# GpSimd gathers expert results without multiplying them, VectorE multiplies and adds them in one operation, and the batches are parted 24, 24, 16

## The chip, the cores and the metric

The kernel runs on one core of a Trainium2 chip. The metric is the device time of one execution in microseconds (us). Three executions of the kernel before took 1029.94, 1032.27 and 1031.87 us, so its median is 1031.87 us. Everything below is read from one further execution under the hardware profiler, which took 1028.74 us; its trace spans 1026.7 us from the first to the last instruction.

## The reference

64 batches of 128 tokens with 128 features go through cross attention to 77 context rows and then through a feed-forward layer with eight experts of which each token uses two, and a ninth that all tokens share:

```python
x = x + xattn(layernorm(x), ctx_768, w_q, w_kv, w_out, b_out)     # 16 heads of 64
x2 = layernorm(x)
logits = x2 @ router_w.T
_, idx = top_k(softmax(logits), 2)
gate[token, idx] = logits[token, idx]                             # 0 for the other experts
for e in range(8):
    h = silu(x2 @ w1[e].T) * (x2 @ w3[e].T)                       # 176 hidden
    moe_out = moe_out + gate[:, e:e + 1] * (h @ w2[e].T)
moe_out = moe_out + (silu(x2 @ sw1.T) * (x2 @ sw3.T)) @ sw2.T     # the shared expert
x = x + moe_out
```

## The kernel before, in words

The program has two stages. In the attention stage, slots `t` of about 10 us each, one batch per slot goes through scores, softmax, values and projection. While later batches do that, the tokens of finished batches are sorted by expert: GpSimd **scatters** each batch's rows with two indirect DMAs (L508, one for each choice of a token) into a table `xs` in device memory. The batches are parted, `PART = [16, 24, 24]`, and each part has a table of its own, so that the experts can begin with the first part while the last one is still being attended to.

In the expert stage TensorE runs a loop over **pieces** `n` of 512 rows. The pieces 0 to 43 are **routed**: 12 for the first part, 16 for the second, 16 for the third. SyncE loads a piece's rows from the table at an address that it reads from a small table (L405), TensorE turns them (`rows_turn`), multiplies them with two slices of the up weights (`up_C`, `up_A`, `up_B`) at addresses that it, too, loads into registers (`pieces`), and two pieces later with the down weights (`down`). ScalarE applies silu and copies the result to `ysb`, VectorE forms the products (`turned`, `hidden_C`, `hidden_A`), and SyncE stores the result `y` to a table `ys` in device memory (L417). The last 16 pieces, 44 to 59, are **shared**: four batches each through the ninth expert, whose result VectorE adds straight to `X` (`shared_add`, L1145). Two more turns of the loop hold only the last two `down`.

When all results of a part are stored, GpSimd fetches them back in the order of the tokens. A **set** `u` is four batches for one of the two choices: four indirect DMAs, here called **gathers** (L624), one for each batch, 128 rows of 128 numbers each, into one of eight buffers `Yr`. There are 32 sets and 128 gathers. For the sets 0 to 23 (`GATED = 24`) GpSimd multiplies each gathered batch by its gate (L634), two sets behind the gathers, so that a gather and a product alternate; VectorE then adds the set with one operation over 512 columns (L1154). For the sets 24 to 31 GpSimd only gathers, and VectorE multiplies and adds in one operation for each batch (L1160, 128 columns, four of them in a set).

Three things set the order. The gathers of a part wait for the stores of all its pieces and for the token table `pos_y`. A set's gathers wait until VectorE has added the set eight before it, whose buffer they take (`e_add`). And VectorE's program is in one fixed order: set `u` is added in turn `add_at[u]` of the piece loop, which is worked out from `SET_PACE`, the number of pieces between two sets, and `SET_AGE`:

```python
for u in range(2 * NS):
    ready = first_of(batch_part(u // 2 * GB) + 1) + LAG + 2
    free = max(free, ready) + SET_PACE
    add_at.append(int(free) + SET_AGE)
```

VectorE adds a set ahead of `hidden_C` of the same turn, so a set that has come late holds VectorE, and then TensorE. SyncE stores four batches of the output (L424) when their shared result and both their sets are in `X`.

Of the kernel before, what the change touches and what calls it, by code (L numbers as in the profile page):

```python
# [5 lines left out]
NB, NQ, D = 64, 128, 128  # L6
# [3 lines left out]
GB = 4  # L10
# [17 lines left out]

CB = 8
NCH = NB // CB  # L30
PART = [16, 24, 24]
NP = len(PART)
GRAN = 256
PGRAN = [2 * (-(-(2 * NQ * n // GRAN + E - 1) // 2)) for n in PART]
CAP = max(PART) * NQ + GRAN
XROWS = E * CAP + E * GRAN
NTHR = max(PART) * NQ // GRAN
RING = 16
# [11 lines left out]
NS = NB // GB  # L50
# [15 lines left out]
def program(nc, x_d, ctx_d, wq_d, wk_d, wv_d, wo_d, bo_d, rw_d, w1_d, w3_d, w2_d,  # L66
# [3 lines left out]
    ACT, ALU, AX = mybir.ActivationFunctionType, mybir.AluOpType, mybir.AxisListType  # L70
    ds = bass.ds
    stack = ExitStack()
    with stack:  # L73
        def sb(name, shape, dt=F):
            return stack.enter_context(nc.sbuf_tensor(name, shape, dt))
# [4 lines left out]
        def sem(name):  # L80
            return stack.enter_context(nc.semaphore(name))
# [5 lines left out]
        X = sb("X", [128, NB, D])  # L87
# [55 lines left out]
        best = sb("best", [128, NCH, 2 * CB])  # L143
# [6 lines left out]
        with ExitStack() as phase_a:  # L150
            def early(name, shape, dt=F):
# [13 lines left out]
        YR = 8  # L165
# [11 lines left out]
        ctx_raw = ctx_raw_t[0:DC, :]  # L177
        TABF = 256 + max(PART) * 2 * E
        tabf = ctx_raw_t[:, 0:TABF]
        Yr = ctx_raw_t[:, TABF:TABF + YR * NT].rearrange("p (r n) -> p r n", r=YR)  # L180
# [23 lines left out]
                 "a_G a_Vhi a_exp a_PThi a_Ohi a_xT a_cg a_cv a_x2h p_cv "  # L204
                 "d_max d_sub d_Vlo d_rec d_On d_PTlo d_res d_bn d_aggr d_cg d_tab d_step d_gate d_posy "
                 "p_ve p_rstd p_xb p_xln p_x2f p_x2lo p_lg p_M p_pos p_step p_Olo "
                 "d_pick p_base p_gate p_cg "
                 "f_T e_T f_C f_A f_B f_y e_hC e_hA e_X e_add g_sC g_sA g_y "
                 "xg0 xg1 xg2 xg3 xg4 xg5 st_y0 st_y1 st_y2").split()
        names += [f"sc{k}_{r}" for k in range(2) for r in range(SCR)] + [f"xp{r}" for r in range(4)] + [f"ga{r}" for r in range(YR)]  # L210
        s = {n: sem(n) for n in names}

        FIRST, LAST = -GB, NB + 1
        P_END = [sum(PART[:p + 1]) // CB - 1 for p in range(NP)]
        P_START = [0] + [c + 1 for c in P_END[:-1]]
# [12 lines left out]
        def wait(eng, name, value):  # L228
            if value > 0:
                eng.wait_ge(s[name], value)  # L230
# [45 lines left out]
        def gathered(eng, u):  # L276
            wait(eng, f"ga{u % YR}", 16 * GB * (u // YR + 1))

        def shared_at(q):
            return NR + ORDER.index(q) + LAG + 1  # L280
# [4 lines left out]
        def first_of(p):  # L285
            return sum(ROUTED[:p])

        def batch_part(b):
            return sum(b >= sum(PART[:p + 1]) for p in range(NP - 1))
# [20 lines left out]
        def rows_loaded(eng, n):  # L310
            eng.wait_ge(s[f"xg{n % XG}"], sum(32 if m < NR else 16 for m in range(n % XG, n + 1, XG)))

        SET_PACE, SET_AGE = 1.65, 5
        GATED = 24
        add_at, free = [], 0.0
        for u in range(2 * NS):
            ready = first_of(batch_part(u // 2 * GB) + 1) + LAG + 2
# [140 lines left out]
        def _(pool):  # L458
# [44 lines left out]
            def index(of, b, k):  # L503
                col = k * CB + b % CB
                return bass.IndirectOffsetOnAxis(ap=of[:, b // CB, col:col + 1], axis=0)
# [116 lines left out]
            def gather(u, i):  # L622
                b, k = u // 2 * GB + i, u % 2
                pool.indirect_dma_start(out=Yr[:, u % YR, i * D:(i + 1) * D], out_offset=None, in_=ys_d[batch_part(b)][:, :],  # L624
                                        in_offset=index(pos_y, b, k)).then_inc(s[f"ga{u % YR}"], 16)

            def gate_row(u, i):
                b, k = u // 2 * GB + i, u % 2
                if i == 0:
                    gathered(pool, u)  # L630
                    pool.wait_ge(s["d_gate"], b // CB + 1)
                col = k * CB + b % CB
                rows = Yr[:, u % YR, i * D:(i + 1) * D]
                pool.tensor_tensor(rows, rows, best[:, b // CB, col:col + 1].broadcast_to([128, D]),  # L634
                                   ALU.mult).then_inc(s["p_gate"], 1)

            for t in range(LAST + 1, TAIL + 1):
                slot(t)
            pool.wait_ge(s["w2_done"], 1)
            GATE_AGE = 2  # L640
            for u in range(2 * NS + GATE_AGE):
                if u < 2 * NS:
                    p = batch_part(u // 2 * GB)
                    if u // 2 * GB == sum(PART[:p]) and u % 2 == 0:
                        for r in range(3):
                            pool.wait_ge(s[f"st_y{r}"], 16 * len(range(r, first_of(p + 1), 3)))
                        pool.wait_ge(s["d_posy"], p + 1)
                    wait(pool, "e_add", u - YR + 1)
                    if 0 < u < GATE_AGE:
                        gathered(pool, u - 1)  # L650
                for i in range(GB):
                    if u < 2 * NS:
                        gather(u, i)
                    if 0 <= u - GATE_AGE < GATED:
                        gate_row(u - GATE_AGE, i)

        @block.scalar
        def _(act):
# [162 lines left out]
        def _(dve):  # L821
# [316 lines left out]
            def X4(q):  # L1138
                return X[:, q * GB:(q + 1) * GB, :].rearrange("p b n -> p (b n)")
# [7 lines left out]
            def add_gathered(u):  # L1147
                q = u // 2
                if add_at[u] >= shared_at(q):
                    wait(dve, "e_X", ORDER.index(q) + 1)  # L1150
                wait(dve, "e_add", u)
                if u < GATED:
                    wait(dve, "p_gate", GB * (u + 1))
                    last = dve.tensor_tensor(X4(q), X4(q), Yr[:, u % YR, :], ALU.add)  # L1154
                else:
                    gathered(dve, u)
                    dve.wait_ge(s["d_gate"], q * GB // CB + 1)  # L1157
                    for i in range(GB):
                        b, col = q * GB + i, u % 2 * CB + (q * GB + i) % CB
                        last = dve.scalar_tensor_tensor(X[:, b, :], Yr[:, u % YR, i * D:(i + 1) * D], best[:, b // CB, col:col + 1],  # L1160
                                                        X[:, b, :], ALU.mult, ALU.add)
                last.then_inc(s["e_add"], 1)

            residual(LAST - 1)
# [1 line left out]
            for n in range(max(NI + LAG + 2, n_end)):  # L1166
                if n + 1 < NR:
                    turned(n + 1)
                if n == 1:
                    moments(LAST + 1)  # L1170
                if on(n - LAG - 1, NR, NI):
                    shared_add(n - LAG - 1 - NR)
                for u in range(2 * NS):
                    if add_at[u] == n:
                        add_gathered(u)
                if n < NI:
                    hidden_C(n)
                    hidden_A(n)
                if LAST + n <= TAIL:
                    slot(LAST + n)  # L1180
                if n == 0:
                    residual(LAST)
# [332 lines left out]
```

## Time and profile before

| what | before |
|---|---|
| median of three executions | 1031.87 us |
| the profiled execution itself | 1028.74 us |
| its span in the trace | 1026.7 us |
| mean granted TensorE clock | 0.975 |
| TensorE matmul, busy | 948.4 us (92%) |
| VectorE, busy | 820.7 us (80%) |
| GpSimd, busy | 743.8 us (72%) |
| ScalarE, busy | 636.1 us (62%) |
| GpSimd's 128 gathers, mean of one | 0.996 us |
| GpSimd's 96 products, mean of one | 0.427 us |

The profile is one execution on the core. PE is TensorE, DVE VectorE, ACT ScalarE, POOL GpSimd, SP SyncE, whose rows are the moments at which it issues DMAs. A row of a timeline gives its start in us from the start of the span, its duration in us, engine, line, operation, the tile written and those read, and how many instructions the row merges; a bracket at its end gives the idle time ahead of it and what ended that. The duration of a GpSimd DMA row is the time that GpSimd takes to make the transfer's descriptors, not the transfer. The starts of matmuls are recorded, their ends are modelled. The granted clock is 1.00 at 2.4 GHz and 0.50 at 1.2 GHz. Of the 1026.7 us, the attention stage takes some 700.

### The profile page before, as it was taken

What the parts mean: (1) busy time and instruction counts of PE and PEld (TensorE: products, weight loads), DVE (VectorE), ACT (ScalarE), POOL (GpSimd) and SP (SyncE); (2) the same over time, 40 slices, a digit from 0 to 9 for tenths busy, and PEclk for the clock granted to TensorE, in tenths of its full rate; (3) what the DMA queues carried; (4) which work ended last, traced back from release to release, by engine and by line L of the source; (5) the groups of instructions that cost most, each with busy time, mean ns of one, the idle gap of its engine ahead of it and who ended that gap; (6) DMA issues with size and microseconds to landing.
All of it is one profiled execution on the core that took longest, in us unless ns stands there. A gap on an engine that the chain in (4) does not pass through costs nothing. (4 is left out here: it accounts for less than half of the span.)

```text
span 1026.7 us, 29059 instructions
## 1 busy us (share of the span) xinstructions
PE 948.4 (92%) x9838; PEld 787.9 (77%) x9838; DVE 820.7 (80%) x1912; ACT 636.1 (62%) x1354; POOL 743.8 (72%) x1107
## 2 busy tenths in 40 slices
PE   7999999999999999999999999986988789989981
PEld 6688878787888878787878888765987679878761
DVE  5999989999989999999999999995644346455755
ACT  4777778877877777777877777654333234334320
POOL 4355655878789788788888878868655840888884
PEclk9999999999999999999999999998999899999995
DMA  9223353324343432423343333444455454559533
GB/s 267 56 56 81 76 146 90 75 65 102 93 91 70 69 76 61 84 58 79 76 101 74 72 72 67 91 111 97 138 175 149 116 150 132 153 147 174 132 98 128
DMA packets 224893, 106.55 MB, mean 104 GB/s; under 512 B 160704, under 2 KB 215520, under 8 KB 224000
## 3 DMA queue, kind: packets, MB, share of 16 engines
q1 hardware_dynamic: 216560, 87.91, 36.7%
q0 software_dynamic: 8192, 16.79, 6.0%
q8 instruction: 84, 1.38, 0.6%
q14 instruction: 57, 0.47, 0.2%
HBM read 38.59 MB, written 34.60 MB: 71 GB/s over the span
## 5 line engine op out<-in xcount | busy, mean ns | idle before, releaser
L558 POOL TENSOR_TENSOR O_lo<-O,O_hi 128x512 f16<-128x512 f32 x128 | 146.8, 1167 | 114.8 <-ACT O_hi L738 114.3
L1070 DVE TENSOR_TENSOR pt_lo<-Q,pt_hi 77x512 f16<-77x512 f32 x256 | 169.1, 682 | 26.8 <-ACT pt_hi L730 25.4
L624 POOL DMA_INDIRECT ctx_raw<-ys,pos_y x128 | 127.5, 996 | 67.0 <-DMA ys<-ysb 37.1
L730 ACT ACTIVATE pt_hi<-Q 77x512 f16<-77x512 f32 x256 | 150.6, 591 | 28.5 <-PE Q L1331 22.0
L508 POOL DMA_INDIRECT xs<-x2cat,pos x128 | 131.6, 1028 | 45.7 <-issue 43.2
L1331 PE MATMUL Q<-ident,P 128*77 128x128 f32 x1024 | 152.9, 279 | 9.4 <-DVE pt_lo L1070 8.3
L706 ACT ACTIVATE v_hi<-W,sc 77x512 f16<-77x512 f32 x128 | 87.8, 687 | 116.2 <-PE W L1197 115.7
L1265 PE MATMUL S<-G,xTm 128*128 128x462 f32 (+1 forms) x384 | 144.5, 511 | 0.4 <-ACT G L720 0.4
L1331 PEld LDWEIGHTS Q<-ident,P 128*77 128x77 f32 x1024 | 116.3, 148 | 15.4 <-issue 11.7
L1265 PEld LDWEIGHTS S<-G,xTm 128*128 128x128 f32 x384 | 70.0, 191 | 52.3 <-issue 43.3
L1029 DVE TENSOR_REDUCE top<-S 128x6 f32<-128x462 f32 (+1 forms) x192 | 107.4, 575 | 1.6 <-PE S L1265 1.2
L720 ACT ACTIVATE G<-W 128x308 f32<-128x308 f32 x252 | 105.1, 417 | 1.4 <-PE W L1197 1.4
L1321 PE MATMUL S<-v_hi,pt_hi 96*128 96x65 f16 x1024 | 103.4, 196 | 2.3 <-issue 1.5
L1039 DVE TENSOR_TENSOR P<-S,top 128x462 f32<-128x462 f32 (+1 forms) x192 | 105.0, 574 | 0.0
L1322 PE MATMUL S<-v_lo,pt_hi 96*128 96x65 f16 x1024 | 102.9, 193 | 0.0
L1323 PE MATMUL S<-v_hi,pt_lo 96*128 96x65 f16 x1024 | 102.5, 193 | 0.0
L1321 PEld LDWEIGHTS S<-v_hi,pt_hi 96*128 96x128 f16 x1024 | 94.5, 97 | 10.0 <-issue 2.4
L1195 PE MATMUL W<-cg_hi,a_hi 96*128 96x308 f32 x252 | 96.9, 384 | 1.6 <-DVE X L907 1.6
L713 ACT ACTIVATE P<-P 128x462 f32<-128x462 f32 (+1 forms) x192 | 96.4, 535 | 0.8 <-DVE P L1039 0.7
L1323 PEld LDWEIGHTS S<-v_hi,pt_lo 96*128 96x128 f16 x1024 | 95.8, 97 | 0.0
L1322 PEld LDWEIGHTS S<-v_lo,pt_hi 96*128 96x128 f16 x1024 | 95.7, 99 | 0.0
L1208 PE MATMUL W<-wo_hi,OT_hi 128*128 128x128 f16 x512 | 90.6, 222 | 1.0 <-DMA OT_lo<-O_lo 1.0
(270 smaller groups left out, 2877.5 us busy)
## 6 DMA issues: line engine op xcount, KB each, us to landing
ys<-ysb SPq DMA_DIRECT2D x44, 256.0 KB
xg_early<-xs SPq DMA_DIRECT2D x60, 128.0 KB
xp<-x2cat SPq DMA_DIRECT2D x64, 64.0 KB, 1.6
y_out<-X SPq DMA_DIRECT2D x16, 256.0 KB
xg_late<-xs SPq DMA_DIRECT2D x28, 128.0 KB
xs<-zero_in SPq DMA_DIRECT2D x24, 128.0 KB, 2.7
X<-x_in SPq DMA_DIRECT2D x9, 256.0 KB, 2.7
xs<-x2cat,pos POOLq DMA_INDIRECT x128, 2.2
```

Source lines behind the costliest of these rows:

```text
L508: pool.indirect_dma_start(out=xs_d[batch_part(b)][:, :], out_offset=index(pos, b, k), in_=x2cat[:, b % RING, :], in_offset=None).then_inc( ...
L558: pool.tensor_tensor(O_lo[:, half_], O[:, (t + 1) % 2, half_], O_hi[:, half_], ALU.subtract).then_inc(s["p_Olo"], 1)
L624: pool.indirect_dma_start(out=Yr[:, u % YR, i * D:(i + 1) * D], out_offset=None, in_=ys_d[batch_part(b)][:, :], in_offset=index(pos_y, b, ...
L720: act.activation(G[:, half_ * GB:half_ * GB + GB, 4 * j + k, :], g_bank(t, k).rearrange("p (b n) -> p b n", b=GB), ACT.Copy).then_inc(s["a ...
L730: act.activation(pt_hi[0:NK, j % 2, c * 512:(c + 1) * 512], QB[q_bank(j, c)][0:NK, :], ACT.Copy).then_inc(s["a_PThi"], 1)
L1029: dve.tensor_reduce(top[:, j % 2, lo:hi], SB[p][:, 0:(hi - lo) * NK].rearrange("p (h k) -> p h k", k=NK), AX.X, ALU.max).then_inc(s["d_max ...
L1070: dve.tensor_tensor(pt_lo[0:NK, j % 2, c * 512:(c + 1) * 512], QB[q_bank(j, c)][0:NK, :], pt_hi[0:NK, j % 2, c * 512:(c + 1) * 512], ALU.s ...
L1265: pe.matmul(SB[p][:, 0:(hi - lo) * NK], xTm[:, j % 2, 0:NQ], G_flat[:, ds((half_ * GB + j) * HK + lo * NK, (hi - lo) * NK)], start=True, s ...
L1321: pe.matmul(out, ph, v_hi[:, b, h, :], start=True, stop=False)
L1322: pe.matmul(out, ph, v_lo[:, b, h, :], start=False, stop=False)
L1323: last = pe.matmul(out, pl, v_hi[:, b, h, :], start=False, stop=True)
L1331: last = pe.transpose(QB[q_bank(j, c)][0:NK, i * NQ:(i + 1) * NQ], P[:, j % 2, h * NK:(h + 1) * NK], ident[:, :])
```

## The change

GpSimd's products are gone: it only gathers, in all 32 sets. VectorE multiplies by the gate and adds in one operation for each batch in all sets, waiting for the set's DMAs itself. The parts become 24, 24 and 16 batches, so that the routed pieces are 16, 16 and 12; the tables of the parts are computed in later slots, the shared pieces begin with the batches of the new third part, and `SET_PACE` falls from 1.65 to 1.3. With these, `add_at` runs from 26 to 66 where it ran from 22 to 76.

```diff
-PART = [16, 24, 24]
+PART = [24, 24, 16]
...
-        SET_PACE, SET_AGE = 1.65, 5
-        GATED = 24
+        SET_PACE, SET_AGE = 1.3, 5
...
-            def gate_row(u, i):
-                b, k = u // 2 * GB + i, u % 2
-                if i == 0:
-                    gathered(pool, u)
-                    pool.wait_ge(s["d_gate"], b // CB + 1)
-                col = k * CB + b % CB
-                rows = Yr[:, u % YR, i * D:(i + 1) * D]
-                pool.tensor_tensor(rows, rows, best[:, b // CB, col:col + 1].broadcast_to([128, D]),
-                                   ALU.mult).then_inc(s["p_gate"], 1)
...
-            GATE_AGE = 2
-            for u in range(2 * NS + GATE_AGE):
-                if u < 2 * NS:
...
-                    if 0 < u < GATE_AGE:
-                        gathered(pool, u - 1)
+            for u in range(2 * NS):
+                p = batch_part(u // 2 * GB)
+                if u // 2 * GB == sum(PART[:p]) and u % 2 == 0:
+                    for r in range(3):
+                        pool.wait_ge(s[f"st_y{r}"], 16 * len(range(r, first_of(p + 1), 3)))
+                    pool.wait_ge(s["d_posy"], p + 1)
+                wait(pool, "e_add", u - YR + 1)
                 for i in range(GB):
-                    if u < 2 * NS:
-                        gather(u, i)
-                    if 0 <= u - GATE_AGE < GATED:
-                        gate_row(u - GATE_AGE, i)
+                    gather(u, i)
...
-                if u < GATED:
-                    wait(dve, "p_gate", GB * (u + 1))
-                    last = dve.tensor_tensor(X4(q), X4(q), Yr[:, u % YR, :], ALU.add)
-                else:
-                    gathered(dve, u)
...
+                gathered(dve, u)
+                dve.wait_ge(s["d_gate"], q * GB // CB + 1)
+                for i in range(GB):
+                    b, col = q * GB + i, u % 2 * CB + (q * GB + i) % CB
+                    last = dve.scalar_tensor_tensor(X[:, b, :], Yr[:, u % YR, i * D:(i + 1) * D], best[:, b // CB, col:col + 1],
+                                                    X[:, b, :], ALU.mult, ALU.add)
```

GpSimd, where the second part's gathers begin, before (`ctx_raw` is the memory of the buffers `Yr`, `ga` the semaphore of a buffer's gathers, `st_y` that of the stores of `y`):

```order
L624 DMA ctx_raw<-ys,pos_y 128x128 [waits d_posy,st_y2,e_add,st_y1,st_y0]
L634 TENSOR_TENSOR ctx_raw<-ctx_raw,best 128x128 [waits d_gate,ga6]
L624 DMA ctx_raw<-ys,pos_y 128x128
L634 TENSOR_TENSOR ctx_raw<-ctx_raw,best 128x128
L624 DMA ctx_raw<-ys,pos_y 128x128 [waits e_add]
```

The same place in the changed kernel, whose lines are numbered one lower here:

```order
L623 DMA ctx_raw<-ys,pos_y 128x128 [waits d_posy,st_y2,e_add,st_y1,st_y0]
L623 DMA ctx_raw<-ys,pos_y 128x128 x3
L623 DMA ctx_raw<-ys,pos_y 128x128 [waits e_add]
```

Between the four gathers of a set nothing stands any more, and between two sets only the wait for VectorE's add of the set eight before.

VectorE, two turns of the routed loop in which a set is added, before (`xT` is the copy of the turned rows, `hC` and `hA` the hidden products):

```order
L1120 COPY xT<-Q0 128x1024 [waits f_B,f_T]
L1154 TENSOR_TENSOR X<-X,ctx_raw 128x512 [waits p_gate,e_add]
L1128 SCALAR_TENSOR_TENSOR hC<-W1,fs,siluC 48x512 [waits f_y,g_sC,f_C]
L1135 SCALAR_TENSOR_TENSOR hA<-S2,fs,siluA 128x512 [waits f_y,g_sA,f_B]
```

And now:

```order
L1102 COPY xT<-Q0 128x1024 [waits f_B,f_T]
L1138 SCALAR_TENSOR_TENSOR X<-ctx_raw,best,X 128x128 [waits d_gate,ga1,e_add]
L1138 SCALAR_TENSOR_TENSOR X<-ctx_raw,best,X 128x128 x3
L1110 SCALAR_TENSOR_TENSOR hC<-W1,fs,siluC 48x512 [waits f_y,g_sC,f_C]
L1117 SCALAR_TENSOR_TENSOR hA<-W0,fs,siluA 128x512 [waits f_y,g_sA,f_B]
```

One operation over 512 columns has become four over 128, ahead of the same `hC`, and the wait is for the DMAs of the set and not for GpSimd's products.

VectorE, the end of its program, before: behind the last shared adds stand nine sets, the first of them with GpSimd's product in it.

```order
L1145 SCALAR_TENSOR_TENSOR X<-Q1,fs,X 128x512 [waits e_add,f_y]
L1154 TENSOR_TENSOR X<-X,ctx_raw 128x512 [waits p_gate,e_add,e_X]
L1160 SCALAR_TENSOR_TENSOR X<-ctx_raw,best,X 128x128 [waits ga0,d_gate,e_add,e_X]
L1160 SCALAR_TENSOR_TENSOR X<-ctx_raw,best,X 128x128 x3
L1160 SCALAR_TENSOR_TENSOR X<-ctx_raw,best,X 128x128 [waits ga1,d_gate,e_add,e_X]
```

And now, where behind the last shared add four sets stand (the last is cut):

```order
L1127 SCALAR_TENSOR_TENSOR X<-Q1,fs,X 128x512 [waits e_add,f_y]
L1138 SCALAR_TENSOR_TENSOR X<-ctx_raw,best,X 128x128 [waits ga4,d_gate,e_add,e_X]
L1138 SCALAR_TENSOR_TENSOR X<-ctx_raw,best,X 128x128 x3
L1138 SCALAR_TENSOR_TENSOR X<-ctx_raw,best,X 128x128 [waits ga5,d_gate,e_add,e_X]
L1138 SCALAR_TENSOR_TENSOR X<-ctx_raw,best,X 128x128 x3
L1138 SCALAR_TENSOR_TENSOR X<-ctx_raw,best,X 128x128 [waits ga6,d_gate,e_add,e_X]
```

## Rows read from the trace of the kernel before

**Rows 1.** The chain of waits that ended last, its end: start, us, what.

```profile
1018.31 1.14 DVE X L1160 x4
...
1023.70 0.53 DVE X L1160 x2
```

**Rows 2.** Timeline of GpSimd from its first gather to its last.

```profile
784.20 0.99 POOL L624 DMA_INDIRECT ctx_raw<-ys,pos_y  x1 [0.30 <-issue]
...
797.35 0.98 POOL L624 DMA_INDIRECT ctx_raw<-ys,pos_y  x1 [0.16 <-issue]
798.36 0.41 POOL L634 TENSOR_TENSOR ctx_raw<-ctx_raw,best 128x128 f32<-128x128 f32 x1
798.92 0.98 POOL L624 DMA_INDIRECT ctx_raw<-ys,pos_y  x1 [0.16 <-issue]
...
870.46 0.98 POOL L624 DMA_INDIRECT ctx_raw<-ys,pos_y  x1 [36.95 <-DMA ys<-ysb]
...
987.21 0.98 POOL L624 DMA_INDIRECT ctx_raw<-ys,pos_y  x1 [0.16 <-issue]
...
1001.01 0.95 POOL L624 DMA_INDIRECT ctx_raw<-ys,pos_y  x1 [0.31 <-issue]
1006.02 0.95 POOL L624 DMA_INDIRECT ctx_raw<-ys,pos_y  x1 [4.06 <-DVE X L1154]
...
1020.31 0.94 POOL L624 DMA_INDIRECT ctx_raw<-ys,pos_y  x1 [0.30 <-issue]
```

**Rows 3.** Timeline of SyncE's queue: the stores of y(12), y(21), y(27) and y(43).

```profile
782.31 0.37 SPq L417 DMA_DIRECT2D ys<-ysb  x1
...
842.62 0.37 SPq L417 DMA_DIRECT2D ys<-ysb  x1
...
867.80 0.37 SPq L417 DMA_DIRECT2D ys<-ysb  x1
...
942.82 0.36 SPq L417 DMA_DIRECT2D ys<-ysb  x1
```

**Rows 4.** Timeline of ScalarE: the silu of two shared pieces, six pieces apart.

```profile
965.20 0.68 ACT L798 ACTIVATE siluC<-W,fs 48x512 f32<-48x512 f32 x1 [2.20 <-PE W L1197]
...
987.56 0.68 ACT L798 ACTIVATE siluC<-W,fs 48x512 f32<-48x512 f32 x1 [2.39 <-PE W L1197]
```

**Rows 5.** Timeline of TensorE: a slow stretch, the last full pieces, the last product.

```profile
798.04 0.27 PE L1439 MATMUL Q<-w,hA 128*128 x1 [0.74 <-issue]
798.77 0.27 PE L1440 MATMUL Q<-w,hC 128*128 x1 [0.46 <-issue]
...
986.71 0.38 PE L1195 MATMUL W<-xg_late,wC_hi 128*128 128x512 f16 x1
...
1005.25 0.77 PE L1439 MATMUL Q<-w,hA 128*128 128x128 f32 x2 [9.14 <-DVE X L1145]
...
1008.37 0.63 PE L1440 MATMUL Q<-w,hC 128*128 128x128 f32 x2
```

**Rows 6.** Stretches: us, busy PE, PEld, DVE, ACT, POOL, PEclk, DMA share, GB/s.

```profile
797.00:804.00 7.00, 3.01 (x12) 1.81 (x10) 0.15 (x1) 0.60 (x1) 6.12 (x10) 0.82 0.44 122
804.00:810.00 6.00, 5.33 (x29) 3.87 (x29) 2.51 (x4) 1.44 (x3) 5.40 (x8) 0.50 0.12 33
...
854.00:870.00 16.00, 16.00 (x163) 15.18 (x163) 9.83 (x14) 7.76 (x12) 0.00 (x0) 1.00 0.46 131
```

**Rows 7.** Stretches of the shared pieces, same columns.

```profile
955.00:970.00 15.00, 15.00 (x102) 11.07 (x101) 10.93 (x16) 5.50 (x9) 13.40 (x19) 1.00 0.54 111
...
997.00:1004.00 7.00, 0.00 (x0) 0.00 (x0) 0.00 (x0) 0.00 (x0) 3.78 (x4) 0.68 0.18 47
```

**Rows 8.** Timeline of VectorE: an add of 512 columns, a held shared add, 24 fused adds.

```profile
941.34 0.68 DVE L1154 TENSOR_TENSOR X<-X,ctx_raw 128x512 f32<-128x512 f32 x1
...
1004.40 0.75 DVE L1145 SCALAR_TENSOR_TENSOR X<-Q,fs,X 128x512 f32<-128x512 f32 x1 [8.49 <-remote]
...
1010.48 7.29 DVE L1160 SCALAR_TENSOR_TENSOR X<-ctx_raw,best,X 128x128 f32<-128x128 f32 x24
```

**Rows 9.** Timeline of GpSimd: gathers that start beside the adds of rows 8.

```profile
941.42 1.46 POOL L624 DMA_INDIRECT ctx_raw<-ys,pos_y  x1 [0.16 <-issue]
...
1011.52 0.94 POOL L624 DMA_INDIRECT ctx_raw<-ys,pos_y  x1 [0.30 <-issue]
```

More of the change, by code:

```diff
@@ L206, in program @@
                  "p_ve p_rstd p_xb p_xln p_x2f p_x2lo p_lg p_M p_pos p_step p_Olo "
-                 "d_pick p_base p_gate p_cg "
+                 "d_pick p_base p_cg "
                  "f_T e_T f_C f_A f_B f_y e_hC e_hA e_X e_add g_sC g_sA g_y "
@@ L639, in _ @@
             pool.wait_ge(s["w2_done"], 1)
-            GATE_AGE = 2
-            for u in range(2 * NS + GATE_AGE):
-                if u < 2 * NS:
[L643 to L648, printed above, removed]
-                    if 0 < u < GATE_AGE:
-                        gathered(pool, u - 1)
+            for u in range(2 * NS):
[5 more added lines that the diff above has]
+                wait(pool, "e_add", u - YR + 1)
                 for i in range(GB):
-                    if u < 2 * NS:
-                        gather(u, i)
-                    if 0 <= u - GATE_AGE < GATED:
-                        gate_row(u - GATE_AGE, i)
+                    gather(u, i)
         @block.scalar
@@ L1151, in add_gathered @@
                 wait(dve, "e_add", u)
-                if u < GATED:
-                    wait(dve, "p_gate", GB * (u + 1))
-                    last = dve.tensor_tensor(X4(q), X4(q), Yr[:, u % YR, :], ALU.add)
-                else:
-                    gathered(dve, u)
[L1157 to L1161, printed above, removed]
+                gathered(dve, u)
[4 more added lines that the diff above has]
+                                                    X[:, b, :], ALU.mult, ALU.add)
                 last.then_inc(s["e_add"], 1)
```

## The prediction

> **What bounds the kernel now.** I read the chain of waits from its end. It ends in VectorE's fused adds of the last sets, the last at 1023.70, and 2.5 us of output store behind it [rows 1]. Those adds follow GpSimd, so the second view is GpSimd's timeline [rows 2]. From 870.46 to its last gather at 1020.31 it hardly stops; its one long pause is 4.06 us for an add of VectorE at 1006.02. A gather with a product takes 1.57 us from start to start (797.35 to 798.92), one alone 1.25 (eleven steps, 987.21 to 1001.01). So the end is GpSimd's. TensorE's last product stands 17.7 us before the end, at 1008.37 + 0.63 = 1009.0 [rows 5], so GpSimd's gain is at most some 10 us unless TensorE comes earlier too.
>
> Hence the third question: what sets TensorE's pace. A routed piece with no gather beside it takes 4.20 us (six from y(21) to y(27), 842.62 to 867.80 [rows 3]), with TensorE busy for all of a stretch of 16 us at full clock [rows 6]. A shared piece takes 3.73 us (six, 965.20 to 987.56 [rows 4]), TensorE again busy all the time [rows 7]. In turn n of the loop piece n goes up and piece n-2 down, so y(12), stored at 782.31, ends turn 14. Behind it stand 29 routed turns, 16 shared turns and two last downs. One of these took 1005.25 to 1009.0, 3.75 us, at half clock, so I take 1.9 each at full clock. 782.31 - 0.66 (from product to store, an estimate) + 29 x 4.20 + 16 x 3.73 + 3.8 = 967.0. TensorE ends at 1009.0: **42 us are lost in the stretch where GpSimd gathers**, 116 gathers up to there, 0.36 us for each. Split at the stores [rows 3] and by GpSimd's gathers in between:
>
> - y(12) to y(27), 15 turns, 32 gathers, the first 9 without products: 85.49 us instead of 63.0. 22.5 lost, 0.70 a gather.
> - y(27) to y(43), 14 routed and 2 shared turns, 45 gathers, all with products: 75.02 instead of 66.3. 8.8 lost, 0.19 a gather.
> - y(43) to 986.71, twelve shared turns, 27 gathers with products: nothing lost.
> - 986.71 to the end of TensorE, 12 gathers without products: 22.3 us instead of 7.5 + 3.8. 11.0 lost, 0.92 a gather.
>
> Gathers close behind one another thus cost TensorE most. In such a stretch its instructions come 0.73 us apart (798.04, 798.77) and it is busy 3.01 of 7 us [rows 5, 6]; behind that the granted clock is 0.50, the 1.2 GHz level, for 6 us [rows 6]. At 997 to 1004 TensorE, VectorE and ScalarE all stand still while GpSimd gathers [rows 7]; VectorE goes on at 1004.40 after 8.49 us [rows 8], 2.4 us after the last of the 12 gathers ended. The rows don't name what is held, so I price it per gather. In the sum a product's pause counts as what spaces the gathers.
>
> **The change, part by part.**
>
> *96 products leave GpSimd.* 0.41 us and a gap each; a set costs it 5.0 us instead of 6.28 (four times 1.25 or 1.57). This takes the bound off GpSimd: 32 sets come to 160 us.
>
> *96 fused adds replace 24 plain ones on VectorE.* 24 fused adds take 7.29 us, 1.21 a set, the plain add 0.68 [rows 8]: 0.5 us more in each of 24 turns. VectorE is busy 9.83 of 16 us undisturbed in routed turns [rows 6] and 10.93 of 15 in shared ones with their adds in them [rows 7], so a turn has some 1.0 to 1.6 us free: nothing on the path. Without that cover it is 24 x 0.5 = 12 us.
>
> *The parts.* 44 routed pieces stay. The first gather now waits for y(15) rather than y(11): 782.31 + 3 x 4.20 = 794.9, and the 2.66 us that lie between the store of y(27) and the gather at 870.46 [rows 2, 3] make it **797.6** instead of 784.20. The third part's stores still end with y(43). The 36.95 us that GpSimd waited for y(27) [rows 2] go, since the first part now feeds 12 sets. The later tables I cost at nothing, since the last attention slots and the first pieces cover them; if one is late, SyncE's loads of rows and then TensorE wait.
>
> *`SET_PACE` 1.3.* Eight buffers take the first 32 gathers at once; from then on a set's gathers wait for the add eight sets earlier, one in 1.3 turns. Undisturbed that is 5.5 us in routed turns and 4.85 in shared ones, beside GpSimd's own 5.0. Where a gather costs TensorE 0.19, a turn takes 4.20 + 3.08 x 0.19 = 4.78 and a set 6.2 us: 1.56 from gather to gather in the mean, what the products make it today. So the ring of buffers can pace the gathers as the products did, though as four and a pause.
>
> *The sum.* What a gather costs in the new pattern no row shows; the rows give it from 0 (shared turns, with products) to 0.92 (the last 12). I price by the nearest stretch. The first 32, unpaced: 0.70, as the first 32 now, 22.4 us. The next 56, sets 8 to 21, mostly beside routed turns and paced by the ring: 0.19, 10.6 us. The last 40, beside shared turns: a turn would be too short for the ring to pace anything (4.85 below 5.0), and only turns longer by 1.1 us make a set 6.28 us; half of that, 0.18 a gather, 7.2 us. Together 40.2, about what is lost now: TensorE ends at 967.0 + 40.2 = 1007.2. Behind it the last shared add, 0.75, four sets at 1.21 and the store, 2.5: 8.1 us. The last set's gathers need the add of turn 56, five turns before TensorE's end, so they are in by then. **Span 1015.3.** The profiled execution took 2.0 us more than its span of 1026.7, and the median of the runs is 3.1 above that execution: 5.2 in all, so 1020.5, stated as **1020 us**, 1.1% faster. The gain is the tail: 17.7 us behind TensorE shrink to 8.1. With 15 us less or 18 more of loss the forecast's own range is 1005 to 1038.
>
> **The rivals.**
>
> *Slower: gathers in close order hold TensorE all along.* For it: the two stretches with gathers 1.25 us apart cost most, 0.92 and 0.70 a gather, and the products that spaced the other 84 are removed; in a burst of four the spacing is 1.25 again. Against it: the last 12 ran 8.9 us before TensorE stopped at 996.1 (1005.25 less its idle 9.14 [rows 5]), so bursts of 5 us with a pause may pass, and a held TensorE holds VectorE's adds, which holds the gathers. At 0.70 for all 128: 89.6 lost, TensorE ends at 1056.6, span 1064.7, time 1070. It decides from the point where the new loss eats the shorter tail: (1026.7 - 8.1 - 967.0) / 128 = 0.40 a gather.
>
> *Faster by more: the ring paces at today's price everywhere.* 88 x 0.19 beside routed turns, none in the shared ones: 16.7 lost, TensorE ends at 983.7, span 991.8, time 997. For it: those two stretches are the rows' plainest prices. Against it: the first 32 come with nothing to pace them.
>
> *Faster still: gathers cost TensorE nothing*, and the 42 us are something that the earlier pieces share. Then 967.0 + 8.1 + 5.2 = 980. Against it stands the stretch at 997 to 1004, where all three engines wait with a DMA share of 0.18 and only gathers run [rows 7]. The Trainium skill, page "SBUF — State Buffer", section "Who interferes with whom", says that DMA never contends with a compute engine and that TensorE and ScalarE wait on nobody; by that rule the time would be this rival's, and this trace speaks against it with 11.0 us lost beside 12 gathers.
>
> *VectorE's adds hold GpSimd.* A plain add stretched the gather that started beside it from 0.98 to 1.46 us [rows 8, 9]. If every gather meets a fused add that does the same, a set takes 4 x (1.25 + 0.48) = 6.9 us, and 32 sets from 797.6 end at 1019; 2.4 to land, 1.2 to add and 2.5 to store make a span of 1025, a time of 1030; if two gathers in a set meet one, 6.0, and GpSimd is done by 989, a time of 1000. I take 1015. Against it: beside 24 fused adds at 1010.48 gathers kept to 0.94 [rows 8, 9]. The same section of the Trainium skill says that a VectorE instruction with two inputs in SBUF contends with a GpSimd instruction that reads SBUF, which would also count against these adds; the trace agrees for the plain add (1.46) and not for the fused ones (0.94).
>
> **How the numbers follow.** Forecast 0.45; slower rival 0.28; faster 0.20; VectorE holding GpSimd 0.05; gathers for nothing 0.02. The range reaches from 992, a little under the faster rival, to 1066, into the slower one, and leaves out its upper part, the 980 and both ends' tails. A measurement of this kernel can tell about 0.2%, 2 us. The forecast's own range lies mostly under 1030: of its 0.45 I count 0.29 as faster, 0.07 within 0.2%, 0.09 slower. With 0.20 + 0.05 + 0.02 faster and 0.28 slower: faster 0.56, same 0.07, slower 0.37.
>
> **What the new profile would show.** First gather near 798, then 32 at 1.25 us with TensorE at half pace and clocks of 0.50 between; from there GpSimd's waits on VectorE's adds, a set each 6 to 6.5 us; stores of y about 4.8 us apart up to y(43); TensorE's last product near 1007; four sets behind it in 5 us. The sum is wrong if the stores lie 6 us or more apart after the first 32 gathers (the slower rival) or at 4.2 to 4.4 (the faster ones); if gathers take 1.4 us or more, VectorE holds GpSimd; if the last sets wait for gathers after TensorE's end, GpSimd is still the bound.

## The result and the profile after

The changed kernel takes **1085.23 us** (median of nine executions, 1077.73 to 1088.93), the kernel before beside it 1029.72: a ratio of 1.053, 95% interval 1.0505 to 1.0556. It is slower; 1020 us and faster were forecast, and the range ended at 1066. The execution under the profiler took 1088.68 us, its span is 1086.9.

The page of the changed kernel: busy times, and the group of the 128 gathers (count, busy us, mean ns of one, idle time ahead of them, what ended most of it).

```profile
PE 970.0 (89%) x9838; PEld 796.9 (73%) x9838; DVE 828.1 (76%) x1984; ACT 633.9 (58%) x1354; POOL 694.9 (64%) x1011
...
L623 POOL DMA_INDIRECT ctx_raw<-ys,pos_y x128 | 121.2, 947 | 156.0 <-DVE X L1138 92.0
```

GpSimd has 49 us less to do and is no longer the bound: ahead of its gathers it waits 92 us for VectorE's adds. The timeline of GpSimd in the changed kernel, beside [rows 2]:

```profile
797.56 0.98 POOL L623 DMA_INDIRECT ctx_raw<-ys,pos_y  x1 [12.62 <-DMA ys<-ysb]
...
836.30 0.94 POOL L623 DMA_INDIRECT ctx_raw<-ys,pos_y  x1 [0.30 <-issue]
870.02 0.94 POOL L623 DMA_INDIRECT ctx_raw<-ys,pos_y  x1 [32.78 <-DVE X L1138]
...
961.71 0.94 POOL L623 DMA_INDIRECT ctx_raw<-ys,pos_y  x1 [3.13 <-DVE X L1138]
...
979.00 0.94 POOL L623 DMA_INDIRECT ctx_raw<-ys,pos_y  x1 [7.55 <-DVE X L1138]
...
1023.70 0.94 POOL L623 DMA_INDIRECT ctx_raw<-ys,pos_y  x1 [5.84 <-DVE X L1138]
...
1037.58 0.94 POOL L623 DMA_INDIRECT ctx_raw<-ys,pos_y  x1 [0.30 <-issue]
1043.20 0.94 POOL L623 DMA_INDIRECT ctx_raw<-ys,pos_y  x1 [4.68 <-DVE X L1138]
```

The first 32 gathers run from 797.56 to 837.24, 1.25 us apart. SyncE's stores of y(16), y(17) and y(43) in the changed kernel, beside [rows 3]:

```profile
798.70 0.37 SPq L416 DMA_DIRECT2D ys<-ysb  x1
839.17 0.37 SPq L416 DMA_DIRECT2D ys<-ysb  x1
...
1000.48 0.36 SPq L416 DMA_DIRECT2D ys<-ysb  x1
```

Between y(16) and y(17) lie 40.47 us, where an undisturbed piece takes 4.20. That is the length of the burst: the store of y(17) comes 1.9 us after its last gather. The stretches of the changed kernel (columns as in [rows 6]):

```profile
810.00:820.00 10.00, 2.61 (x7) 0.66 (x7) 0.00 (x0) 0.00 (x0) 7.55 (x8) 0.50 0.20 52
820.00:830.00 10.00, 1.49 (x4) 0.78 (x4) 0.00 (x0) 0.00 (x0) 7.55 (x8) 0.50 0.20 52
...
838.00:846.00 8.00, 3.63 (x21) 3.71 (x22) 2.55 (x5) 2.45 (x4) 0.00 (x0) 0.50 0.25 72
846.00:870.00 24.00, 24.00 (x230) 22.31 (x229) 13.44 (x23) 11.06 (x17) 0.00 (x0) 0.96 0.52 147
```

Beside the burst TensorE makes 11 products in 20 us at a granted clock of 0.50 (1.2 GHz), VectorE and ScalarE none, with the DMA engines 20% busy. When GpSimd waits, TensorE needs some 6 us more (it is busy 3.63 of the 8 us from 838) and is then busy all the time. Who is late shows in two timelines of the changed kernel. TensorE, the last down product of y(17), and the pace later:

```profile
801.85 0.39 PE L1418 MATMUL Q<-w,hC 128*128 x2
...
826.65 0.37 PE L1417 MATMUL W<-w,hA 128*128 x1 [2.44 <-issue]
829.44 0.37 PE L1417 MATMUL W<-w,hA 128*128 x1 [2.42 <-issue]
```

ScalarE, which copies that result:

```profile
838.55 0.60 ACT L791 ACTIVATE ysb<-Q 128x512 f32<-128x512 f32 x1 [34.52 <-remote]
```

The product is on record at 801.85 and, by its modelled end, was over by 802.24, and TensorE went on to the next ones; ScalarE, which copies it, goes on at 838.55, 1.3 us after the burst, released by a signal that the trace calls "remote". So what comes late is the *signal* of TensorE's product, as far as the trace shows (a product that itself ended late would look the same), and from 819 on TensorE itself comes down to one product in 2.1 to 2.8 us.

The end of the changed kernel on VectorE, the last shared add and four sets:

```profile
1078.88 0.75 DVE L1127 SCALAR_TENSOR_TENSOR X<-Q,fs,X 128x512 f32<-128x512 f32 x1
1079.54 4.82 DVE L1138 SCALAR_TENSOR_TENSOR X<-ctx_raw,best,X 128x128 f32<-128x128 f32 x16
```

TensorE's last product ends at 1078.8, and 8.1 us stand behind it. Undisturbed it would end 25 routed turns, 16 shared turns and two downs after y(16): 798.70 - 0.66 + 105.0 + 59.7 + 3.8 = 966.5. **112 us are lost**: 36.3 by the first 32 gathers (1.13 each), 53.0 from y(17) to y(43) by 63 gathers (0.84 each: 161.31 instead of 24 x 4.20 + 2 x 3.73), 23 behind y(43).

### The profile page after: what moved, and what is told of

Read it like the earlier page. It is cut to its first block and busy times, and to the rows that moved or that the text cites. A ratio compares the mean times of both kernels' runs of the same rounds, so it can differ in the third digit from the quotient of the medians.

```text
span 1086.9 us, 29010 instructions
## 1 busy us (share of the span) xinstructions
PE 970.0 (89%) x9838; PEld 796.9 (73%) x9838; DVE 828.1 (76%) x1984; ACT 633.9 (58%) x1354; POOL 694.9 (64%) x1011
## 5 line engine op out<-in xcount | busy, mean ns | idle before, releaser
L623 POOL DMA_INDIRECT ctx_raw<-ys,pos_y x128 | 121.2, 947 | 156.0 <-DVE X L1138 92.0
L1102 DVE COPY xT<-Q 128x1024 f16<-128x1024 f16 x44 | 30.4, 691 | 112.2 <-remote 44.2
L780 ACT ACTIVATE siluC<-W,fs 48x512 f32<-48x512 f32 x60 | 40.8, 680 | 100.6 <-PE W L1175 48.9
```

## The experiments

Three theories stood at first: A, gathers without pauses between them hold TensorE; B, the new parts do it; C, VectorE's fused adds do it. To compare kernels I take the stretch from y(16) to y(43), 25 routed and 2 shared turns: undisturbed 112.5 us.

**Products alone (e2) and parts alone (e3).**

```
 e2 (kernel before):  -GATED = 24               +GATED = 0
 e3 (kernel before):  -PART = [16, 24, 24]      +PART = [24, 24, 16]
```

> The kernel before with GATED = 0 alone: parts, SET_PACE and tables are kept. Theory A: slower than 1055, since all 128 gathers come without pauses. Theory B (the parts): within 1 per cent of the kernel before, 1020 to 1040. Theory C (VectorE's fused adds): slower too, but with TensorE losing time in turns where sets are added and not where gathers run.

> The kernel before with the parts 24, 24, 16 alone: the products on GpSimd, GATED = 24 and SET_PACE = 1.65 are kept. Theory A: no slower than 1045, perhaps faster by up to 15 us because GpSimd's wait of 37 us goes. Theory B (the parts): above 1060.

e2: 1078.62 us, ratio 1.0565 (1.0515 to 1.0614). e3: 1016.91 us, ratio 0.9956 (0.9936 to 0.9975). Moving the products away from GpSimd is the whole loss; the parts are a small gain. Theory B falls. As `GATED = 0` also gives VectorE its fused adds in all sets, e2 doesn't part theory A from theory C; e4b does.

**No gathers at all (e4b).** GpSimd clears the eight buffers once, so the routed results are missing from this kernel's output.

```
-                for i in range(GB):
-                    gather(u, i)
+                if u < YR:
+                    pool.memset(Yr[:, u, :], 0.0).then_inc(s[f"ga{u}"], 16 * GB)
...
-                gathered(dve, u)
+                gathered(dve, min(u, u % YR))
```

> The changed kernel with its 128 gathers left out: GpSimd clears the eight buffers once, and VectorE makes the same fused adds of them. Theory A: TensorE's path is what the undisturbed pieces gave, it ends near 967 and the time is 970 to 985. Theory C (VectorE's fused adds hold TensorE): above 1010, with the stores of y more than 4.5 us apart from turn 26 on.

976.12 us, ratio 0.9499 (0.9445 to 0.9553). TensorE's last product and the stores of y(16) and y(43), without gathers:

```profile
965.70 0.39 PE L1418 MATMUL Q<-w,hC 128*128 128x128 f32 x2
```

```profile
799.03 0.37 SPq L416 DMA_DIRECT2D ys<-ysb  x1
...
911.00 0.36 SPq L416 DMA_DIRECT2D ys<-ysb  x1
```

111.97 us, nothing lost, with all 128 fused adds in place. Theory C falls. The kernel before was not run without gathers; that its 42 us are the gathers' too is argued from TensorE's end, 966.1 here and 967.0 by the prediction's sum. The product and the copy that lay 36 us apart in the changed kernel follow each other at once here (TensorE, then ScalarE):

```profile
802.19 0.39 PE L1418 MATMUL Q<-w,hC 128*128 x2
```

```profile
802.61 0.60 ACT L791 ACTIVATE ysb<-Q 128x512 f32<-128x512 f32 x1 [1.75 <-PE Q L1418]
```

**A pause behind each gather (e1b, e6, e10).** A product that nobody reads, of 128, 32 or 256 columns, follows each gather of the changed kernel:

```
+            def space(cols=128):
+                spaces[0] += 1
+                pool.wait_ge(s["spaced"], spaces[0])
+                pool.tensor_tensor(gap[:, 0:cols], gap[:, 256 - cols:256], best[:, 0, 0:1].broadcast_to([128, cols]),
+                                   ALU.mult).then_inc(s["spaced"], 1)
...
                     gather(u, i)
+                    space()             # e6: space(32), e10: space(256)
```

> The changed kernel with a useless GpSimd product of 128 columns behind each gather, from the first on. Theory A (gathers without pauses hold TensorE's signals; spaced by 1.57 us from a clean start they hold nothing): TensorE loses less than 10 us in all, and GpSimd is the bound: 797.6 + 128 x 1.57 = 998.6, with 6 us behind it a span near 1005 and 1000 to 1020 by the clock of the runs. Theory A0 (each spaced gather costs TensorE 0.2 to 0.4 us all the same, as the prediction priced it): 1020 to 1040. Theories B (the parts) and C (VectorE's fused adds): above 1070, as the changed kernel.

> The changed kernel with a useless product of 32 columns instead of 128 behind each gather, some 1.45 us from gather to gather. Theory A does not say where between a pitch of 1.25 (backlog) and 1.57 (none) the point lies: below 1010 if this pause suffices, above 1050 if it doesn't. Theory A0 (a price for each gather that falls evenly with the pitch): 1030 to 1060.

> The changed kernel with a useless product of 256 columns behind each gather, a pitch of some 1.9 us. GpSimd alone needs 797.6 + 128 x 1.9 = 1041, so the time is 1040 to 1055. What it tells is TensorE's path: at a pitch of 1.57 its pieces beside gathers took 6.0 us instead of 4.2; if the loss falls on steeply with the pitch, as it did from 1.41 to 1.57, they take 4.2 to 4.5 here, if slowly, 5 us and more.

e1b: 1019.25 us, ratio 0.991 (0.9884 to 0.9936): **more work on GpSimd makes the changed kernel faster, by some 64 us by the two ratios (1.053 and 0.991).** e6: 1072.9, ratio 1.0426 (1.0371 to 1.0481). e10: 1031.57 in one execution. The pitch and the stores of e1b (GpSimd, then SyncE at y(16) and y(43)):

```profile
809.94 0.98 POOL L623 DMA_INDIRECT ctx_raw<-ys,pos_y  x1 [0.16 <-issue]
810.95 0.41 POOL L635 TENSOR_TENSOR a_gap<-a_gap,best 128x128 f32<-128x128 f32 x1
811.52 0.98 POOL L623 DMA_INDIRECT ctx_raw<-ys,pos_y  x1 [0.16 <-issue]
```

```profile
799.00 0.37 SPq L416 DMA_DIRECT2D ys<-ysb  x1
...
940.58 0.36 SPq L416 DMA_DIRECT2D ys<-ysb  x1
```

And of e10:

```profile
850.97 0.98 POOL L623 DMA_INDIRECT ctx_raw<-ys,pos_y  x1 [0.16 <-issue]
851.97 0.62 POOL L635 TENSOR_TENSOR a_gap<-a_gap,best 128x256 f32<-128x256 f32 x1
852.75 0.98 POOL L623 DMA_INDIRECT ctx_raw<-ys,pos_y  x1 [0.16 <-issue]
```

```profile
797.09 0.37 SPq L416 DMA_DIRECT2D ys<-ysb  x1
...
913.50 0.36 SPq L416 DMA_DIRECT2D ys<-ysb  x1
```

At a pitch (the time from one gather's start to the next) of 1.57 us the stretch takes 141.58 us, 29.1 lost beside 82 gathers; at 1.78, 116.41, 3.9 lost beside 65. Theories B and C, above 1070, fall with e1b. Between A and A0 it lies at the edge: its 1019.25 us are within A's 1000 to 1020, but A's "less than 10" was wrong by three times, and 0.35 a gather is A0's price of 0.2 to 0.4; 1.57 from a clean start is not enough beside routed turns. Behind y(43) e1b loses 0.4, so beside shared turns it is. A0 falls with e6, above its 1060, where the loss doesn't go down evenly with the pitch. E10's time is below the 1040 to 1055 expected, as its pitch is 1.78 and not 1.9; its stores lie 4.3 us apart in the mean, as the steep fall would have it. It loses 23 us behind y(43) for another reason: there VectorE waits for sets that GpSimd, now too slow, brings late.

**All gathers of the old scheme spaced (e5).** The parts 24, 24, 16, products on GpSimd, and `space()` behind the 40 gathers that have no product.

```
                     if 0 <= u - GATE_AGE < GATED:
                         gate_row(u - GATE_AGE, i)
+                    elif u < 2 * NS:
+                        space()
```

> The kernel before with the parts 24, 24, 16, and with a useless product behind those 40 gathers that have none: the first eight and the last 32. Theory A: the backlog that the first eight gathers begin, and that the products behind them do not clear, never arises; TensorE loses 22 us less at the start and 11 less at the end, GpSimd is the bound, 1000 to 1012, 1 to 2 per cent below the run with the parts alone. Theory A0 (a price for each gather): GpSimd has 13 us more to do and TensorE wins 10 at most, within 1 per cent of the run with the parts alone.

1019.17 us, ratio 0.9897 (0.984 to 0.9954), beside 0.9956 (0.9936 to 0.9975) with the parts alone: the intervals overlap, so the gain is not settled. From y(16) to y(43) 132.2 us, 19.7 lost instead of 26.4. A's 1 to 2 per cent did not come; A0's 1 per cent held (0.6 by the two ratios), with TensorE ending 9.5 us earlier, at 987.6 instead of 997.1.

**The same pause cut otherwise (e7, e8).** Two or four products behind the four gathers of a set.

```
                 for i in range(GB):
                     gather(u, i)
+                for i in range(2):      # e8: range(4)
+                    space()
```

> The changed kernel with two useless products of 128 columns behind the four gathers of a set instead of one behind each gather: a set takes GpSimd some 6.1 us, as with four single pauses (6.28), but its four gathers follow one another 1.25 us apart. Theory P (a pause lets TensorE's signals out in proportion to its length, however it is cut): TensorE's pieces beside gathers stay near 6.0 us and the time within 1 per cent of the spaced kernel, 1010 to 1030. Theory Q (a pause has a dead part at its start, so one long pause is worth more than four short ones): pieces below 5 us, TensorE done before 985, the time 995 to 1012. Theory R (four gathers in close order already start a backlog that the pause doesn't clear): above 1040.

> The same with four useless products behind the four gathers of a set, some 7.2 us a set, so GpSimd alone needs 797.6 + 32 x 7.2 = 1028 and bounds the kernel near 1035 to 1045 where nothing else does. What it tells is TensorE's path beside a pause of 2.3 us: Theory P: pieces near 5 us; theory Q: near 4.2 to 4.5; theory R: 6 us and more.

e7: 1064.97 us, ratio 1.0322 (1.028 to 1.0364). e8: 1023.36, ratio 0.9944 (0.9918 to 0.9969). GpSimd in e8:

```profile
801.74 0.94 POOL L623 DMA_INDIRECT ctx_raw<-ys,pos_y  x1 [0.30 <-issue]
802.70 1.84 POOL L635 TENSOR_TENSOR a_gap<-a_gap,best 128x128 f32<-128x128 f32 x4
804.69 0.98 POOL L623 DMA_INDIRECT ctx_raw<-ys,pos_y  x1
```

Where VectorE does not hold it, a set takes 5.82 us in e7 and 6.75 in e8, a mean pitch of 1.45 and 1.69. E7 came out as theory R has it (above 1040), e8's pieces as theory P (5.1 us in the mean). Theory Q (one long pause is worth more) falls: four gathers in a row and 1.84 us of pause still cost 25.4 us. E7's 6.1 us for a set had been meant to equal e1b's 6.28 and came out shorter, so its 77.7 us belong between e6 and e1b; e8's set, expected at 7.2 us, came out shorter too, and its time stayed below the 1035 to 1045 expected.

**Half the bytes, half the rows (e9, e12).**

```
 e9:   -in_=ys_d[...][:, :]      +in_=ys_d[...].rearrange("r (h c) -> (r h) c", h=2)      (64 columns of Yr)
 e12:  -out=Yr[:, ...]           +out=Yr[0:64, ...]      (pos_y[0:64])
```

> The changed kernel, each gather fetching 64 numbers a row instead of 128 (half the bytes, as many rows and descriptors; VectorE adds the 64 columns that come, so the other half of the routed result is left out). If the bytes of the gathers hold TensorE, its loss halves: 1030 to 1055. If it is the making and handing over of descriptors, nothing changes: 1070 to 1090.

> The changed kernel, each gather fetching 64 rows instead of 128, each of 128 numbers: half as many rows and half the bytes (VectorE adds 64 partitions, so the routed result of the other 64 tokens of a batch is left out). Halving the bytes alone changed nothing (1082). If the share of its time that GpSimd spends on making descriptors holds TensorE, and a gather of 64 rows takes clearly less than 0.95 us with the same 0.30 behind it, that share falls and TensorE loses less than half: below 1030. If each gather costs TensorE a fixed amount, however many rows it has, 1070 and more.

1081.94 and 1089.39 us, one execution each, and 87.8 and 90.0 us lost from y(16) to y(43), where the changed kernel lost 89.3. Neither half the bytes nor half the rows change the loss. The group of the gathers in e12:

```profile
L624 POOL DMA_INDIRECT ctx_raw<-ys,pos_y x128 | 115.8, 905 | 160.4 <-DVE X L1139 97.4
```

A gather of 64 rows takes GpSimd 0.905 us, of 128 rows 0.947: the time, too, hangs on the gather and not on its rows. So e12 doesn't tell a fixed price per gather from a price for GpSimd's time in gathers, which hardly fell.

All of them in one table, y(16) to y(43) less 112.5 us:

| kernel | pitch of gathers, us | store of y(16), y(43) | lost, us | gathers in it | lost for each |
|---|---|---|---|---|---|
| changed | 1.25 | 798.70, 1000.48 | 89.3 | 94 | 0.95 |
| e6 | 1.41 | 797.05, 988.39 | 78.9 | 90 | 0.88 |
| e7 | 1.25, mean 1.45 | 797.25, 987.45 | 77.7 | 91 | 0.85 |
| e1b | 1.57 | 799.00, 940.58 | 29.1 | 82 | 0.35 |
| e8 | 1.25, mean 1.69 | 799.50, 937.38 | 25.4 | 79 | 0.32 |
| e11 (below) | 1.67 | 797.80, 911.37 | 1.1 | 68 | 0.02 |
| e10 | 1.78 | 797.09, 913.50 | 3.9 | 65 | 0.06 |

The pitches are those within a set's gathers and, where given, of undelayed sets. With GpSimd's waits counted in, the order is another: from the 33rd gather to y(43) the changed kernel's gathers lie 2.07 us apart in the mean, further than e10's, and yet they cost 0.84 each. The mean doesn't price them; how close they follow one another does.

**A version from it (e11).** The pitch that costs nothing beside routed turns, the shorter one beside shared turns, none at the end.

```
-        SET_PACE, SET_AGE = 1.3, 5
+        SET_PACE, SET_AGE = 1.4, 5
...
                     gather(u, i)
+                    if u < 27:
+                        space(192 if u < 18 else 128)
```

> The changed kernel with a useless product of 192 columns behind each gather of the sets 0 to 17 (beside routed pieces, a pitch of some 1.67 us, between 1.57, which cost 0.35 us a gather there, and 1.77, which cost 0.06), of 128 columns in the sets 18 to 26 (beside shared pieces, where a pitch of 1.57 cost nothing) and none in the last five, which should come when TensorE is nearly done; SET_PACE 1.4. GpSimd needs 72 x 1.67 + 36 x 1.57 + 20 x 1.25 = 202 us from 797.3, so it ends at 999; with 6 us behind it a span of 1005, 1.0 to 1.5 per cent below the kernel spaced evenly and 2 per cent below the kernel before. If the last five sets hold TensorE before it has ended, or 1.67 costs as much as 1.57, it is within 1 per cent of the evenly spaced kernel, 1010 to 1020.

**1007.56 us, ratio 0.9787 (0.9771 to 0.9802), below both kernels**, and a span of 1005.1 where 1005 was expected. GpSimd, the two pitches' last gather, and VectorE behind the end of TensorE:

```profile
850.19 0.98 POOL L623 DMA_INDIRECT ctx_raw<-ys,pos_y  x1 [0.16 <-issue]
851.19 0.52 POOL L635 TENSOR_TENSOR a_gap<-a_gap,best 128x192 f32<-128x192 f32 x1
851.86 0.98 POOL L623 DMA_INDIRECT ctx_raw<-ys,pos_y  x1 [0.16 <-issue]
...
998.79 0.94 POOL L623 DMA_INDIRECT ctx_raw<-ys,pos_y  x1 [0.31 <-issue]
```

```profile
996.49 1.14 DVE L1149 SCALAR_TENSOR_TENSOR X<-ctx_raw,best,X 128x128 f32<-128x128 f32 x4 [3.88 <-DMA ctx_raw<-ys,pos_y]
1001.43 1.14 DVE L1149 SCALAR_TENSOR_TENSOR X<-ctx_raw,best,X 128x128 f32<-128x128 f32 x4 [3.80 <-DMA ctx_raw<-ys,pos_y]
```

The stretches of e11, routed, shared, and behind TensorE:

```profile
850.00:900.00 50.00, 50.00 (x496) 47.12 (x493) 37.44 (x68) 22.14 (x35) 44.72 (x60) 1.00 0.66 167
900.00:940.00 40.00, 40.00 (x277) 30.05 (x275) 32.10 (x61) 16.83 (x26) 35.71 (x50) 1.00 0.73 146
...
975.00:1005.00 30.00, 0.00 (x0) 0.00 (x0) 6.83 (x24) 0.00 (x0) 18.94 (x20) 0.50 0.25 72
```

TensorE is busy in every microsecond of two stretches in which GpSimd gathers all along, at full clock, and ends at 969.3 (its last product, at 968.92, took 0.39), 3 us after e4b's. Then only GpSimd is left: the last gather comes at 998.79, 29.5 us later. The bound is GpSimd again, as before, but of TensorE's 42 us of loss some 4 are left. By the interval e11 is 2.0 to 2.3% below the kernel before.

## Why the prediction was wrong

What held. GpSimd ceased to be the bound. The first gather came at 797.56, forecast 797.6. The fused adds cost nothing on the path (e4b), and a gather beside them was not stretched: 0.947 in the mean, so VectorE doesn't hold GpSimd, as its rival would have it. Four sets and the store behind TensorE took 8.1 us, forecast 8.1. TensorE's path without gathers, worked out as 967.0, was measured as 966.1 (e4b). (Of the gathers of the kernel before, 119 and not 116 had started by TensorE's end at 1009.0; that makes 0.35 us of 0.36.) In the span the forecast missed one term alone, the loss beside gathers: 40.2 us forecast, 112 measured, and 1015.3 - 40.2 + 112 = 1087 is the span of 1086.9. The 5.2 us from the span to the time were off too: the median came 1.7 below the profiled span. That term held 3.1 us by which the median of three executions lay above the profiled one, which is scatter; it changes neither the sign nor the cause.

The step that failed is the sentence that *the ring of buffers can pace the gathers as the products did, though as four and a pause*. It priced 96 of the 128 gathers, at 0.19 and 0.18; the runs gave 0.84 for those between y(17) and y(43), where the stores lay 6.2 us apart in the mean (161.31 / 26), the prediction's own sign of the slower rival. It took the mean pitch, 1.56, for what prices a gather; the mean came out at 2.07 and the price rose all the same. It was wrong in two ways. First, the ring paces only where VectorE adds set by set. Once TensorE is held, VectorE's adds are late, come in twos and threes, and free as many buffers at once. After the first 32, GpSimd gathers in runs of 4 to 16, from 961.71 on in runs of 8, 8, 8, 8 and 12, each behind a wait of 3 to 8 us for an add, 1.25 us apart within. Second, even four in a row with a steady pause are not as good as spaced ones: e7, whose mean pitch of 1.45 is the nearest to the forecast's 1.56, lost 0.85 a gather, and e8, at 1.69, still 0.32, against 0.02 for e11's even 1.67. *In the sum a product's pause counts as what spaces the gathers* was right, and e1b shows it best: products that compute nothing take some 64 us off.

The smaller miss is the first 32 gathers, 0.70 forecast from a stretch in which only nine had come without products; they cost 1.13, because all 32 came so, and TensorE got next to nothing done until the last of them was through. The row that showed it was at hand, 0.92 for the last 12 gathers, and so was the pause of 8.49 us that ended 2.4 us after them [rows 8]: a hold that lasts as long as the burst makes the price of a burst its length less what TensorE still has in hand, not a price for each gather.

The slower rival named this mechanism, gathers in close order that hold TensorE all along, and the point from which it decides, 0.40 a gather. Its size was too small, 0.70 against a measured 112 / 128 = 0.88; at 0.88 its own sum gives 967.0 + 112 + 8.1 + 5.2 = 1092 us, near the 1085. Its chance of 0.28 leaned on the argument that a held TensorE holds VectorE's adds and these hold the gathers. That chain exists (92 us of GpSimd's waits) but it makes pauses between runs of 4 to 16, where pauses between single gathers were wanted.

The Trainium skill, page "SBUF — State Buffer", section "Who interferes with whom", says, of the ports of SBUF, that DMA never contends with a compute engine and that TensorE waits on nobody. The rival by that rule, 980 us, would have been right for the kernel without gathers (976). With them TensorE is held all the same, 89.3 us in one stretch, so the rule can't be read as "gathers cost TensorE nothing"; no row says that the hold is at SBUF's ports, and e9 agrees with the rule in so far as the bytes of the transfers are not what counts.

What stays open is where GpSimd's gathers and TensorE's signals meet: the trace names only "remote". Why e3, with the same pitch of 1.57, loses next to nothing from 853.81 to 904.96 (twelve pieces of 4.26) is open too; GpSimd pauses there for 2.7, 1.6 and 7.6 us between sets, but from 886.99 to 905 it doesn't. And that shared turns bear a pitch at which routed ones lose may come from their fewer products (102 in 15 us against 163 in 16 [rows 6, 7]) or from the addresses that TensorE loads into registers in routed turns alone; that is argued, no run varied it.

## What to carry to other kernels

Work that looks like load on the engine that bounds the kernel can be what spaces that engine's DMAs. Before it is taken away, price the stretches of the trace in which the DMAs already run without it, and if the hold lasts as long as the burst, price the burst by its length. Back-to-back indirect DMAs of GpSimd want a pause behind each one (here 1.57 us from start to start beside shared turns, 1.67 beside routed ones), and a ring of buffers doesn't give it, since late consumers free buffers in bunches. When the producers and the bound are both measured, choose the pitch per stage: e11 does it and is 2.1% faster than the kernel before (2.0 to 2.3).

## What the runs showed of the hardware

The hold is steep in the pitch: beside routed turns 0.88 us lost a gather at 1.41 us, 0.35 at 1.57, 0.02 at 1.67 (though e3 bore 1.57 for twelve routed pieces). What comes late are TensorE's signals, by 36 us in the burst of 32 where e4b shows 0.03, and its own next products, while ScalarE and VectorE only wait for them. Half the bytes and half the rows of a gather change neither the loss nor, by more than 0.05 us, GpSimd's time for it.

VectorE's fused adds and GpSimd's products do disturb each other: four adds take 1.13 us in the changed kernel and 1.14 at the end of e11, where GpSimd makes no products, and 1.54 to 2.08 in e10, beside products of 256 columns, which take up to 0.76 us beside them instead of 0.62. Two such rows of e10:

```profile
920.82 1.86 DVE L1148 SCALAR_TENSOR_TENSOR X<-ctx_raw,best,X 128x128 f32<-128x128 f32 x4 [3.47 <-DMA ctx_raw<-ys,pos_y]
...
933.27 2.01 DVE L1148 SCALAR_TENSOR_TENSOR X<-ctx_raw,best,X 128x128 f32<-128x128 f32 x4 [0.82 <-DMA ctx_raw<-ys,pos_y]
```

The same section of the Trainium skill says that a VectorE instruction with two inputs in SBUF contends with a GpSimd instruction that reads SBUF; these rows agree with it. GpSimd's gathers kept their time beside fused adds (0.947 in the mean of the changed kernel), but not beside the plain add, which stretched one from 0.98 to 1.46 [rows 8, 9].
